# Loading an int32 mask matrix as it is, on another queue, in place of casting it to bf16 on the way

## The chip, the cores and the metric

One NeuronCore of a Trainium2 chip runs the program. The metric is the device time of one execution in microseconds; the median of several runs is compared.

## The reference

```python
# x0: (1024, 12500) int32 of 0 and 1; W: (12500, 16) float32
m = (x0 > 0).astype(W.dtype)
s = m @ W
q = m @ jnp.sum(W * W, axis=-1)
return 0.5 * (jnp.sum(s * s, axis=-1) - q)      # (1024,)
```

## The kernel before

The 12500 fields lie on the partitions. The host has laid them as 97 chunks of 128 fields (`CHUNKS`), a chunk being 128 partitions by 1024 columns (the batch, `BATCH`), and two rests of 64 and 32 rows (`LEFT_ROWS`) folded to 768 columns (`LEFT`), which come first. The matrix x_dram is int32, 51.25 MB. The first 92 chunks (`MAIN`) are processed in pairs (`PAIR`), the last five (`TAIL`) by groups of batch tiles (`TILE_GROUPS`): the tail of tiles 0 to 3, then of 4 and 5, of 6, and of 7, stored so by the host.

**Loads.** All loads of x are issued by GpSimd (POOL). Source int32 and destination bf16 differ, so each casts on the way. Two buffers of 14 chunks, x_half[0] (part of the tile x_first, behind the rests) and x_half[1], take turns: one load with the rests, three of 14 chunks, and then the list `BLOCKS`, whose entries are (buffer, first chunk in it, chunks): 14, 8, 6, 4 and 4. The tail comes in five pieces (`PIECES`: group, first chunk, chunks) into a free part of x_half[0] (`TAIL_AT`), the group of the last tile in 3 and 2 chunks. A load into a buffer waits on `mask_ready` until the masks of what lay there are made. W comes over SP's queue as w (99 x 16 f32 a partition, the rests' rows among them).

**Preparation.** VectorE splits w into three bf16 parts, and likewise -0.5 times the row sums of w squared (`q_half`), and puts both side by side in wq_parts: 3 x 17 columns a chunk, the moving operand of every product. The square w_sq is a product on GpSimd, L129.

**Masks and products.** VectorE compares each pair of chunks with 0 (`pair_mask`, L189, the comparison at L187) into one of two slots of masks, bf16. TensorE (L241) takes each 128 x 128 of a mask as its stationary operand against the 51 columns, 8 tiles a chunk, summed in PSUM over all chunks (acc, a bank for each tile). `mask_used` gives a slot back.

**Closing.** When the first seven tiles are complete (`acc_done` 1), `add_parts` adds the three parts of each; then of the last tile; then the sums of all are squared and halved, added up with the 17th column into y (L236), and stored by SP (L112).

Of the kernel before, what the change touches and what calls it, by code (L numbers as in the profile page):

```python
# [33 lines left out]
BLOCKS = [(0, 0, HALF), (1, 0, 8), (1, 8, 6), (0, 0, 4), (0, 4, 4)]  # L34
TAIL_AT = (0, 8)
# [8 lines left out]

PIECES = [(0, 0, 5), (1, 0, 5), (2, 0, 5), (3, 0, 3), (3, 3, 2)]


def build(nc: bass.Bass, x: bass.AP, W: bass.AP, out: bass.AP):
# [5 lines left out]
    with ExitStack() as ctx:  # L54
        def sb(name, shape, dt):
            return ctx.enter_context(nc.sbuf_tensor(name, shape, dt))

        def sem(name):
            return ctx.enter_context(nc.semaphore(name))

        x_first = sb("x_first", [P, LEFT + HALF * BATCH], BF16)
        x_left = x_first[:, 0:LEFT]
        x_half = [x_first[:, LEFT:LEFT + HALF * BATCH], sb("x_half1", [P, HALF * BATCH], BF16)]
        masks = sb("masks", [P, RING, PAIR * BATCH], BF16)
        mask_tail = sb("mask_tail", [P, TAIL * BATCH], BF16)
# [14 lines left out]
        w_squared = sem("w_squared")  # L80
        half_loaded = [sem(f"half_loaded{h}") for h in range(2)]
        block_loaded = [sem(f"block_loaded{n}") for n in range(len(BLOCKS))]
        piece_loaded = [sem(f"piece_loaded{n}") for n in range(len(PIECES))]
# [10 lines left out]
        PREP_STEPS = 10  # L94
        CLOSE_STEPS = 4

        def block_start(n):
            return 2 * TURNS * HALF + sum(k for _, _, k in BLOCKS[:n])

        def piece_place(n):  # L100

            g, c, k = PIECES[n]
            j, tiles = TILE_GROUPS[g]
            return (j * TAIL + c * tiles) * P, k * tiles * P
# [3 lines left out]
        @block.sync  # L108
        def _(sp):
            sp.dma_start(w[:, :, :], W).then_inc(w_loaded, 16)  # L110
            sp.wait_ge(close_done, CLOSE_STEPS)
            sp.dma_start(out, y[:, :]).then_inc(out_stored, 16)  # L112
            sp.wait_ge(out_stored, 16)

        @block.gpsimd
        def _(pool):

            def load_block(n):
                h, c, k = BLOCKS[n]
                at = LEFT + block_start(n) * BATCH  # L120
                pool.dma_start(x_half[h][:, c * BATCH:(c + k) * BATCH],  # L121
                             x[:, at:at + k * BATCH]).then_inc(block_loaded[n], 16)

            at = LEFT + HALF * BATCH
            pool.dma_start(x_first[:, :], x[:, 0:at]).then_inc(half_loaded[0], 16)  # L125
            for b in range(1, 2 * TURNS):
                if b == 2:
                    pool.wait_ge(w_loaded, 16)
                    nc.gpsimd.tensor_tensor(w_sq[:, :, :], w[:, :, :], w[:, :, :],  # L129
                                            ALU.mult).then_inc(w_squared, 1)  # L130
                if b >= 2:

                    pool.wait_ge(mask_ready, (b - 1) * HALF_PAIRS)
                at = LEFT + b * HALF * BATCH
                pool.dma_start(x_half[b % 2][:, :], x[:, at:at + HALF * BATCH]).then_inc(half_loaded[b % 2], 16)  # L135


            pool.wait_ge(mask_ready, (2 * TURNS - 1) * HALF_PAIRS)
            load_block(0)
            pool.wait_ge(mask_ready, 2 * TURNS * HALF_PAIRS)  # L140
            load_block(1)
            load_block(2)

            pool.wait_ge(mask_ready, (2 * TURNS + 1) * HALF_PAIRS)
            load_block(3)
            load_block(4)
            h, c = TAIL_AT
            for n in range(len(PIECES)):
                a, size = piece_place(n)
                at = LEFT + MAIN * BATCH + a  # L150
                pool.dma_start(x_half[h][:, c * BATCH + a:c * BATCH + a + size],  # L151
                             x[:, at:at + size]).then_inc(piece_loaded[n], 16)


        @block.vector
        def _(dve):

            def w_part(t):
                return wq_parts[:, :, t, 0:FACTORS]
# [5 lines left out]
            nc.vector.tensor_copy(w_part(0), w[:, :, :]).then_inc(prep_done, 1)  # L165
            dve.wait_ge(prep_done, 1)
            nc.vector.tensor_tensor(w_rest[:, :, :], w[:, :, :], w_part(0), ALU.subtract).then_inc(prep_done, 1)  # L167
            dve.wait_ge(prep_done, 2)
            nc.vector.tensor_copy(w_part(1), w_rest[:, :, :]).then_inc(prep_done, 1)  # L169
            dve.wait_ge(prep_done, 3)  # L170
            nc.vector.tensor_tensor(w_part(2), w_rest[:, :, :], w_part(1), ALU.subtract).then_inc(prep_done, 1)  # L171

            dve.wait_ge(w_squared, 1)
            nc.vector.tensor_reduce(q[:, :], w_sq[:, :, :], AX_X, ALU.add).then_inc(prep_done, 1)  # L174
            dve.wait_ge(prep_done, 5)
            nc.vector.tensor_scalar(q_half[:, :], q[:, :], -0.5, None, ALU.mult).then_inc(prep_done, 1)
            dve.wait_ge(prep_done, 6)
            nc.vector.tensor_copy(q_part(0), q_half[:, :]).then_inc(prep_done, 1)
            dve.wait_ge(prep_done, 7)
            nc.vector.tensor_tensor(q_rest[:, :], q_half[:, :], q_part(0), ALU.subtract).then_inc(prep_done, 1)  # L180
            dve.wait_ge(prep_done, 8)
            nc.vector.tensor_copy(q_part(1), q_rest[:, :]).then_inc(prep_done, 1)
            dve.wait_ge(prep_done, 9)
# [28 lines left out]
            def tail_mask(n):  # L212
                a, size = piece_place(n)
                h, c = TAIL_AT
                return make_mask(mask_tail[:, a:a + size], x_half[h][:, c * BATCH + a:c * BATCH + a + size])

            for n in range(len(PIECES)):
                dve.wait_ge(piece_loaded[n], 16)
                tail_mask(n).then_inc(tail_ready, 1)
# [11 lines left out]
            dve.wait_ge(close_done, 2)  # L231
            half = sums[:, :, 0:FACTORS]
            nc.vector.scalar_tensor_tensor(out=half, in0=half, scalar=0.5, in1=half, op0=ALU.mult,  # L233
                                           op1=ALU.mult).then_inc(close_done, 1)
            dve.wait_ge(close_done, 3)
# [3 lines left out]
        def _(pe):  # L239
# [4 lines left out]
            def weights_of(chunk):  # L244
                return wq_parts[:, bass.ds(chunk, 1), :, :].rearrange("p c t f -> p (c t f)")
# [24 lines left out]
            def tail_products(n):  # L270
                g, first, k = PIECES[n]
                j, tiles = TILE_GROUPS[g]
                a, _ = piece_place(n)
                pe.wait_ge(tail_ready, n + 1)
                for c in range(k):
                    for t in range(tiles):
                        at = a + (c * tiles + t) * P
                        last = product(j + t, mask_tail[:, at:at + P], weights_of(MAIN + first + c),
                                       stop=first + c == TAIL - 1)
                return last  # L280

            for n in range(len(PIECES)):
# [42 lines left out]
```

## Time and profile before

| | |
|---|---|
| median of 3 runs | 129.28 us (129.16 to 130.14) |
| profiled execution, its own time | 130.05 us |
| its span | 128.3 us |
| busy: TensorE, VectorE, GpSimd | 37.7, 46.5, 10.7 us |
| read from HBM | 52.06 MB |

The span is the time from the first to the last instruction that the profile shows; the execution's own time has 1.75 us around it. Busy times overlap each other. The profiled execution is one run, and need not be the median one.

### The profile page before, as it was taken

How to read it: one execution, taken by the hardware profiler on the slowest of the kernel's cores; microseconds unless marked ns; L12 is line 12 of the kernel's file. 1: busy time of each engine (PE TensorE's matmuls, PEld its weight loads, DVE VectorE, ACT ScalarE, POOL GpSimd, SP SyncE). 2: the span in 40 equal slices, each digit the busy share in tenths (PEclk: the TensorE clock that was granted, in tenths of full speed). 3: DMA queues.
4: the chain of work that ended last, by engine and by line, in shares of the span. 5: the costliest groups of instructions: out<-in, count | busy, mean ns of one | idle time of the engine just before them, and what ended most of it. 6: DMA issues, size and time to landing. Idle time of an engine off the chain costs nothing.

```text
span 128.3 us, 1923 instructions
## 1 busy us (share of the span) xinstructions
PE 37.7 (29%) x792; PEld 33.2 (26%) x792; DVE 46.5 (36%) x66; POOL 10.7 (8%) x19
## 2 busy tenths in 40 slices
PE   0000000188000870005810029300095090722461
PEld 0000000177000750004710028200085090622450
DVE  0299940276001760007700048200374250540453
POOL 4260000001000010000010000300003700000000
PEclk9999999999955586555685555955558655555555
DMA  4997989999989898979797979797999999999950
GB/s 113 291 283 160 264 188 232 206 232 197 241 188 250 179 250 179 259 170 259 170 268 170 259 170 259 170 259 170 225 220 204 216 203 217 210 212 211 205 87 1
DMA packets 2305, 26.45 MB, mean 206 GB/s; under 512 B 384, under 2 KB 768, under 8 KB 1152
## 3 DMA queue, kind: packets, MB, share of 16 engines
q0 software_dynamic: 2016, 25.63, 94.3%
q1 hardware_dynamic: 288, 0.82, 2.1%
q14 instruction: 1, 0.01, 0.0%
HBM read 52.06 MB, written 0.00 MB: 406 GB/s over the span
## 4 chain that ended last, share of the span: by engine, by line
DMA 79%; DVE 8%; PE 6%; issue 2%; POOL 2%; POOLq 0%; DVEq 0%; ACTq 0%
DMA x_first<-x_dram 79%; DVE masks L187 7%; PE acc L241 6%; POOL x_first L151 1%; POOL x_first L121 1%; DVE sums L222 0%; POOLq L54 0%; DVE mask_left L187 0%; DVE sums L233 0%; DVE y L236 0%; DVE mask_tail L187 0%; DVEq L202 0%; ACTq L54 0%
## 5 line engine op out<-in xcount | busy, mean ns | idle before, releaser
L241 PE MATMUL acc<-wq_parts,masks 128*128 x736 | 34.5, 214 | 61.2 <-DVE masks L187 60.2
L241 PEld LDWEIGHTS acc<-wq_parts,masks 128*128 128x128 bf16 x736 | 30.9, 115 | 64.9 <-issue 64.6
L187 DVE TENSOR_SCALAR masks<-x_first 128x2048 bf16<-128x2048 bf16 x25 | 16.9, 692 | 32.1 <-DMA x_first<-x_dram 28.2
L187 DVE TENSOR_SCALAR masks<-x_half 128x2048 bf16<-128x2048 bf16 x21 | 14.2, 694 | 32.1 <-DMA x_half<-x_dram 29.1
L241 PE MATMUL acc<-wq_parts,mask_left 64*128 64x51 bf16 (+1 forms) x16 | 0.6, 217 | 24.8 <-DVE mask_left L187 24.8
L241 PEld LDWEIGHTS acc<-wq_parts,mask_left 64*128 64x128 bf16 (+1 forms) x16 | 0.4, 109 | 24.8 <-issue 24.8
L121 POOL DMA_DIRECT2D x_first<-x_dram x3 | 1.6, 532 | 32.3 <-DVE masks L187 32.3
L165 DVE CAST wq_parts<-w 128x1584 bf16<-128x1584 f32 x1 | 1.8, 1802 | 5.5 <-DMA w<-W_dram 5.5
L187 DVE TENSOR_SCALAR mask_tail<-x_first 128x2560 bf16<-128x2560 bf16 (+4 forms) x5 | 2.1, 427 | 3.1 <-DMA x_first<-x_dram 2.8
L241 PE MATMUL acc<-wq_parts,mask_tail 128*128 128x51 bf16 x40 | 2.6, 222 | 1.8 <-DVE mask_tail L187 1.7
L129 POOL TENSOR_TENSOR w_sq<-w 128x1584 f32<-128x1584 f32 x1 | 2.8, 2822 | 3.1 <-DMA w<-W_dram 3.1
L187 DVE TENSOR_SCALAR mask_left<-x_first 128x768 bf16<-128x768 bf16 x1 | 0.4, 360 | 6.7 <-DMA x_first<-x_dram 6.7
L167 DVE TENSOR_TENSOR w_rest<-w,wq_parts 128x1584 f32<-128x1584 f32 x1 | 2.7, 2701 | 0.0
L151 POOL DMA_DIRECT2D x_first<-x_dram x5 | 2.7, 565 | 0.0
L241 PEld LDWEIGHTS acc<-wq_parts,mask_tail 128*128 128x128 bf16 x40 | 2.0, 119 | 2.4 <-DVE mask_tail L187 2.2
L135 POOL DMA_DIRECT2D x_first<-x_dram x1 | 0.6, 599 | 23.1 <-DVE masks L187 23.1
L121 POOL DMA_DIRECT2D x_half<-x_dram x2 | 1.1, 534 | 16.5 <-DVE masks L187 16.5
L135 POOL DMA_DIRECT2D x_half<-x_dram x2 | 1.1, 534 | 15.2 <-DVE masks L187 15.2
L171 DVE TENSOR_TENSOR wq_parts<-w_rest,wq_parts 128x1584 bf16<-128x1584 f32 x1 | 1.8, 1807 | 0.0
L169 DVE CAST wq_parts<-w_rest 128x1584 bf16<-128x1584 f32 x1 | 1.8, 1805 | 0.0
L174 DVE TENSOR_REDUCE q<-w_sq 128x99 f32<-128x1584 f32 x1 | 1.8, 1794 | 0.0
L125 POOL DMA_DIRECT2D x_first<-x_dram x1 | 0.7, 677 | 0.8 <-ACTq L54 0.8
(12 smaller groups left out, 3.6 us busy)
## 6 DMA issues: line engine op xcount, KB each, us to landing
x_half<-x_dram POOLq DMA_DIRECT2D x2, 3584.0 KB, 33.5
x_first<-x_dram POOLq DMA_DIRECT2D x2, 3584.0 KB, 27.1
x_first<-x_dram POOLq DMA_DIRECT2D x1, 3776.0 KB, 23.0
x_half<-x_dram POOLq DMA_DIRECT2D x1, 2048.0 KB, 20.4
x_first<-x_dram POOLq DMA_DIRECT2D x2, 1024.0 KB, 17.8
x_half<-x_dram POOLq DMA_DIRECT2D x1, 1536.0 KB, 27.1
w<-W_dram SPq DMA_DIRECT2D x1, 792.0 KB, 4.7
x_first<-x_dram POOLq DMA_DIRECT2D x1, 640.0 KB, 22.5
```

Source lines behind the costliest of these rows:

```text
L121: pool.dma_start(x_half[h][:, c * BATCH:(c + k) * BATCH], x[:, at:at + k * BATCH]).then_inc(block_loaded[n], 16)
L125: pool.dma_start(x_first[:, :], x[:, 0:at]).then_inc(half_loaded[0], 16)
L129: nc.gpsimd.tensor_tensor(w_sq[:, :, :], w[:, :, :], w[:, :, :], ALU.mult).then_inc(w_squared, 1)
L135: pool.dma_start(x_half[b % 2][:, :], x[:, at:at + HALF * BATCH]).then_inc(half_loaded[b % 2], 16)
L151: pool.dma_start(x_half[h][:, c * BATCH + a:c * BATCH + a + size], x[:, at:at + size]).then_inc(piece_loaded[n], 16)
L165: nc.vector.tensor_copy(w_part(0), w[:, :, :]).then_inc(prep_done, 1)
L167: nc.vector.tensor_tensor(w_rest[:, :, :], w[:, :, :], w_part(0), ALU.subtract).then_inc(prep_done, 1)
L169: nc.vector.tensor_copy(w_part(1), w_rest[:, :, :]).then_inc(prep_done, 1)
L171: nc.vector.tensor_tensor(w_part(2), w_rest[:, :, :], w_part(1), ALU.subtract).then_inc(prep_done, 1)
L174: nc.vector.tensor_reduce(q[:, :], w_sq[:, :, :], AX_X, ALU.add).then_inc(prep_done, 1)
L187: return nc.vector.tensor_scalar(dst, src, 0.0, None, ALU.is_gt)
L241: return nc.tensor.matmul(acc[:, j, 0:PARTS * COLS], mask, weights, start=start, stop=stop, skip_group_check=True)
```

## The change

All loads move to SP's queue and keep int32: x_first and x_half1 are int32 tiles of twice the bytes, rows of up to 60 KB a partition. The loads after the four big ones are 14, 10, 8 and 4 chunks; the tail has a tile of its own, x_tail, int32, and comes in four loads, one a group of tiles. The masks are made from int32. The square of w is a VectorE instruction between the first cast and the subtraction. GpSimd has no instructions of the kernel left. The closing is spread between the last masks: tiles 0 to 3 are added and squared ahead of the masks of tiles 6 and 7, then tiles 4 to 6 and 7 are added, and squared together.

```diff
-BLOCKS = [(0, 0, HALF), (1, 0, 8), (1, 8, 6), (0, 0, 4), (0, 4, 4)]
-TAIL_AT = (0, 8)
+BLOCKS = [(0, 0, HALF), (1, 0, 10), (0, 0, 8), (1, 10, 4)]
...
-PIECES = [(0, 0, 5), (1, 0, 5), (2, 0, 5), (3, 0, 3), (3, 3, 2)]
...
-        x_first = sb("x_first", [P, LEFT + HALF * BATCH], BF16)
+        x_first = sb("x_first", [P, LEFT + HALF * BATCH], I32)
         x_left = x_first[:, 0:LEFT]
-        x_half = [x_first[:, LEFT:LEFT + HALF * BATCH], sb("x_half1", [P, HALF * BATCH], BF16)]
+        x_half = [x_first[:, LEFT:LEFT + HALF * BATCH], sb("x_half1", [P, HALF * BATCH], I32)]
         masks = sb("masks", [P, RING, PAIR * BATCH], BF16)
+        x_tail = sb("x_tail", [P, TAIL * BATCH], I32)
...
             sp.dma_start(w[:, :, :], W).then_inc(w_loaded, 16)
+            at = LEFT + HALF * BATCH
+            sp.dma_start(x_first[:, :], x[:, 0:at]).then_inc(half_loaded[0], 16)
+            for b in range(1, 2 * TURNS):
+                if b >= 2:
+
+                    sp.wait_ge(mask_ready, (b - 1) * HALF_PAIRS)
+                at = LEFT + b * HALF * BATCH
+                sp.dma_start(x_half[b % 2][:, :], x[:, at:at + HALF * BATCH]).then_inc(half_loaded[b % 2], 16)
+
+
+            sp.wait_ge(mask_ready, (2 * TURNS - 1) * HALF_PAIRS)
+            load_block(0)
+            sp.wait_ge(mask_ready, 2 * TURNS * HALF_PAIRS)
+            load_block(1)
+            sp.wait_ge(mask_ready, (2 * TURNS + 1) * HALF_PAIRS)
+            load_block(2)
+            load_block(3)
+            for g in range(len(TILE_GROUPS)):
+                a, size = group_place(g)
+                at = LEFT + MAIN * BATCH + a
+                sp.dma_start(x_tail[:, a:a + size], x[:, at:at + size]).then_inc(group_loaded[g], 16)
...
-        @block.gpsimd
-        def _(pool):
...
             nc.vector.tensor_copy(w_part(0), w[:, :, :]).then_inc(prep_done, 1)
+            nc.vector.tensor_tensor(w_sq[:, :, :], w[:, :, :], w[:, :, :], ALU.mult).then_inc(prep_done, 1)
...
+            tail_mask(0)
+            tail_mask(1)
             dve.wait_ge(acc_done, 1)
-            add_parts(0, TILES - 1).then_inc(close_done, 1)
+            add_parts(0, 4).then_inc(close_done, 1)
+            tail_mask(2)
+            dve.wait_ge(close_done, 1)
+            half_square(0, 4).then_inc(close_done, 1)
+            tail_mask(3)
             dve.wait_ge(acc_done, 2)
-            add_parts(TILES - 1, 1).then_inc(close_done, 1)
...
+            add_parts(4, 3).then_inc(close_done, 1)
+            dve.wait_ge(acc_done, 3)
+            add_parts(7, 1).then_inc(close_done, 1)
+            dve.wait_ge(close_done, 4)
+            half_square(4, 4).then_inc(close_done, 1)
+            dve.wait_ge(close_done, 5)
             nc.vector.tensor_reduce(y[:, :], sums[:, :, :], AX_X, ALU.add).then_inc(close_done, 1)
...
-            for n in range(len(PIECES)):
-                last = tail_products(n)
-                if n == 2 or n == len(PIECES) - 1:
+            for g, (first, tiles) in enumerate(TILE_GROUPS):
+                a, _ = group_place(g)
+                pe.wait_ge(tail_ready, g + 1)
+                for c in range(TAIL):
+                    for t in range(tiles):
+                        at = a + (c * tiles + t) * P
+                        last = product(first + t, mask_tail[:, at:at + P], weights_of(MAIN + c),
+                                       stop=c == TAIL - 1)
+                if g != 1:
```

## Rows read from the trace of the kernel before

**Rows 1.** The page: the chain that ended last, by engine, and what was read.
```profile
HBM read 52.06 MB, written 0.00 MB: 406 GB/s over the span
...
DMA 79%; DVE 8%; PE 6%; issue 2%; POOL 2%; POOLq 0%; DVEq 0%; ACTq 0%
```

**Rows 2.** The same chain in order of time: start us, duration us, what.
```profile
1.23 23.03 DMA x_first<-x_dram
...
29.55 0.89 PE acc L241 x16
...
31.45 26.64 DMA x_first<-x_dram
...
64.28 27.66 DMA x_first<-x_dram
...
101.30 23.62 DMA x_first<-x_dram
```

**Rows 3.** Windows, one stretch: from, to, length; busy of each engine; PE clock, DMA share, GB/s written.
```profile
58.09:91.93 33.84, 10.09 (x224) 8.90 (x224) 9.52 (x14) 1.58 (x3) 0.60 1.01 217
```

**Rows 4.** Timeline around the second load: start, duration, instruction, idle time before.
```profile
41.29 1.29 DVE L187 TENSOR_SCALAR masks<-x_half 128x2048 bf16<-128x2048 bf16 x2 [10.14 <-DMA x_half<-x_dram]
...
44.80 2.19 DVE L187 TENSOR_SCALAR masks<-x_half 128x2048 bf16<-128x2048 bf16 x3 [0.32 <-PE acc L241]
```

**Rows 5.** DMA queues from 2.8 to 4.1 us: packets, MB, share of 16 engines.
```profile
q1 hardware_dynamic: 80, 0.51, 98.2%
```

**Rows 6.** Timeline of the last load of four chunks, the tail and the closing.
```profile
118.68 1.29 DVE L187 TENSOR_SCALAR masks<-x_first 128x2048 bf16<-128x2048 bf16 x2 [3.54 <-DMA x_first<-x_dram]
...
121.74 0.83 DVE L187 TENSOR_SCALAR mask_tail<-x_first 128x2560 bf16<-128x2560 bf16 x1 [1.77 <-DMA x_first<-x_dram]
...
122.62 1.05 PE L241 MATMUL acc<-wq_parts,mask_tail 128*128 128x51 bf16 x20 [1.53 <-DVE mask_tail L187]
123.30 0.49 DVE L187 TENSOR_SCALAR mask_tail<-x_first 128x1280 bf16<-128x1280 bf16 x1 [0.73 <-DMA x_first<-x_dram]
...
124.59 0.57 DVE L187 TENSOR_SCALAR mask_tail<-x_first 128x384 bf16<-128x384 bf16 x2
125.08 0.66 DVE L222 TENSOR_REDUCE sums<-acc 128x119 f32<-128x357 f32 x2
...
126.10 0.29 DVE L236 TENSOR_REDUCE y<-sums 128x8 f32<-128x136 f32 x1
```

**Rows 7.** Timeline of the start.
```profile
0.74 0.38 SPq L110 DMA_DIRECT2D w<-W_dram  x1
...
5.51 1.80 DVE L165 CAST wq_parts<-w 128x1584 bf16<-128x1584 f32 x1 [5.51 <-DMA w<-W_dram]
...
16.96 0.61 DVE L184 TENSOR_TENSOR wq_parts<-q_rest,wq_parts 128x99 bf16<-128x99 f32 x1
```

**Rows 8.** Windows of the first rows and of the last: columns as in rows 3.
```profile
1.70:2.80 1.10, 0.00 (x0) 0.00 (x0) 0.00 (x0) 0.74 (x2) 1.00 1.00 202
...
123.45:124.90 1.45, 1.22 (x21) 0.81 (x17) 0.93 (x3) 0.00 (x0) 0.50 0.14 20
```

**Rows 9.** Groups by shape: line, engine, instruction, count | busy us, mean ns | idle before.
```profile
L187 DVE TENSOR_SCALAR masks<-x_first 128x2048 bf16<-128x2048 bf16 x25 | 16.9, 692 | 32.1 <-DMA x_first<-x_dram 28.2 <-PE acc L241 3.9
...
L167 DVE TENSOR_TENSOR w_rest<-w,wq_parts 128x1584 f32<-128x1584 f32 x1 | 2.7, 2701 | 0.0
...
L222 DVE TENSOR_REDUCE sums<-acc 128x119 f32<-128x357 f32 x1 | 0.5, 522 | 0.0
...
L233 DVE SCALAR_TENSOR_TENSOR sums<-sums 128x128 f32<-128x128 f32 x1 | 0.3, 292 | 0.0
...
L176 DVE TENSOR_SCALAR q_half<-q 128x99 f32<-128x99 f32 x1 | 0.2, 211 | 0.0
L222 DVE TENSOR_REDUCE sums<-acc 128x17 f32<-128x51 f32 x1 | 0.2, 211 | 0.0
```

More of the change, by code:

```diff
@@ L79, in build @@
         w_loaded = sem("w_loaded")
-        w_squared = sem("w_squared")
         half_loaded = [sem(f"half_loaded{h}") for h in range(2)]
         block_loaded = [sem(f"block_loaded{n}") for n in range(len(BLOCKS))]
-        piece_loaded = [sem(f"piece_loaded{n}") for n in range(len(PIECES))]
+        group_loaded = [sem(f"group_loaded{g}") for g in range(len(TILE_GROUPS))]
         prep_done = sem("prep_done")
@@ L92, in build, with group_place @@
         out_stored = sem("out_stored")
-        PREP_STEPS = 10
-        CLOSE_STEPS = 4
+        PREP_STEPS = 11
+        CLOSE_STEPS = 6
         def block_start(n):
             return 2 * TURNS * HALF + sum(k for _, _, k in BLOCKS[:n])
-        def piece_place(n):
-            g, c, k = PIECES[n]
+        def group_place(g):
             j, tiles = TILE_GROUPS[g]
-            return (j * TAIL + c * tiles) * P, k * tiles * P
+            return j * TAIL * P, tiles * TAIL * P
         block = ctx.enter_context(nc.Block())
@@ L113, in _ @@
             sp.wait_ge(out_stored, 16)
-        @block.gpsimd
-        def _(pool):
[L118 to L147, printed above, removed]
-            for n in range(len(PIECES)):
[L149 to L152, printed above, removed]
         @block.vector
@@ L210, in _, with tail_mask @@
                     pair_mask(k % RING, h, c + n * PAIR)
[L212 to L219, printed above, removed]
+            def tail_mask(g):
+                a, size = group_place(g)
+                dve.wait_ge(group_loaded[g], 16)
+                make_mask(mask_tail[:, a:a + size], x_tail[:, a:a + size]).then_inc(tail_ready, 1)
             def add_parts(j, k):
@@ L225, in add_parts, with half_square @@
                     AX_X, ALU.add)
-            dve.wait_ge(acc_done, 1)
-            add_parts(0, TILES - 1).then_inc(close_done, 1)
-            dve.wait_ge(acc_done, 2)
-            add_parts(TILES - 1, 1).then_inc(close_done, 1)
[L231 to L235, printed above, removed]
+            def half_square(j, k):
+                half = sums[:, j:j + k, 0:FACTORS]
+                return nc.vector.scalar_tensor_tensor(out=half, in0=half, scalar=0.5, in1=half, op0=ALU.mult,
+                                                      op1=ALU.mult)
+            tail_mask(0)
+            tail_mask(1)
+            dve.wait_ge(acc_done, 1)
+            add_parts(0, 4).then_inc(close_done, 1)
[3 more added lines that the diff above has]
+            tail_mask(3)
+            dve.wait_ge(acc_done, 2)
+            add_parts(4, 3).then_inc(close_done, 1)
[4 more added lines that the diff above has]
+            dve.wait_ge(close_done, 5)
             nc.vector.tensor_reduce(y[:, :], sums[:, :, :], AX_X, ALU.add).then_inc(close_done, 1)
@@ L268, in _ @@
                     last.then_inc(mask_used, 1)
[L270 to L275, printed above, removed]
+            for g, (first, tiles) in enumerate(TILE_GROUPS):
+                a, _ = group_place(g)
+                pe.wait_ge(tail_ready, g + 1)
+                for c in range(TAIL):
                     for t in range(tiles):
                         at = a + (c * tiles + t) * P
[L278 to L282, printed above, removed]
-                last = tail_products(n)
-                if n == 2 or n == len(PIECES) - 1:
+                        last = product(first + t, mask_tail[:, at:at + P], weights_of(MAIN + c),
+                                       stop=c == TAIL - 1)
+                if g != 1:
                     last.then_inc(acc_done, 1)
```

20 lines of the change are left out of this document (12 added, 8 removed).

## The prediction

> **What bounds the kernel now.** I read the chain of waits first: 79% of the span is DMA x_first<-x_dram [rows 1]. In order of time it is three long transfers with short pieces of work between: one lands at 24.26 (23.03 us), one at 58.09, one at 91.93, and the last at 124.91 [rows 2]. The 16 DMA engines never pause between these: their share is 1.01 in each steady stretch [rows 3]. A load of 14 chunks reads 14 x 1024 x 4 B x 128 = 7.34 MB of int32 and two of them take 58.09 to 91.93, 33.84 us, or 434 GB/s read, 217 GB/s written as bf16 [rows 3]. So the bound is the int32 side of the loads, and the change leaves all 52.06 MB of reads [rows 1] as they are.
>
> VectorE and TensorE have slack. After a landing seven pairs of masks come in some 6 us (41.29 to 47.0, 2.19 us for the last three), and ahead of them the engine had waited 10.14 us for the load [rows 4]. Their speed counts in two places: at the end behind the last load, and where a buffer must be freed in time.
>
> **Part 1, the load as a plain int32 copy on SP's queue.** Reads stay equal, writes double from 217 to 434 GB/s. No stretch of the trace has these engines writing 434 GB/s for long. The only plain copy is w on SP's queue, 792 KB in rows of 6336 B; in the stretch where it runs alone the engines are 98.2% busy and move 390 GB/s [rows 5]. The casting queue itself loses rate on short rows: the tail piece of 655 KB (5120 B read a row) came 1.57 us after the one ahead (masks at 121.74 and 123.30, less DVE's 0.01), 417 GB/s, while the piece of 1.31 MB came in 3.06 (118.68 to 121.74), 428 [rows 6]. So short rows cost a fixed few ns each: 1.57 less 1.51 (0.655 MB at 434) is 0.06 us for 8 rows per engine. I therefore lay w's lower rate on its short rows and start-up, and take 434 GB/s for rows of 57 KB. Bounds: no difference, and w's 390 for all 51.25 MB of x, 131.4 against 118.1 us, 13.3 us more. For fixed costs of rows I add 0.1 us: 12 loads at 0.01 more each, as w's rows look a little dearer.
>
> **Part 2, the start.** w is issued at 0.74 in both kernels, x_first behind it; it moves from POOL to SP, behind w's issue of 0.38 us [rows 7]. Through 2.8 to 4.1 us the queue of x moved nothing [rows 5], so x began where w's rows ended, and starts no earlier on SP. But from w's landing (5.51 less 0.05, say 5.45) to x_first's at 24.26 are 18.8 us [rows 2, 7], and 7.73 MB at 434 GB/s take 17.8. At the other end an engine lags too: through 123.45 to 124.90 the engines' share is only 0.14 [rows 8], one or two of 16 still at work. As two loads take 33.83 us (24.26 to 58.09) and 33.84 (58.09 to 91.93) [rows 2], this lag of some 1.4 us is one delay of the start carried to the end, and not a slower engine. Of the 1.0 us that x_first loses I let all go, since GpSimd's issues, its product w_sq and the second queue, which the trace has in these microseconds, are gone. Bounds: nothing (whatever stalls the first rows comes back), and 2.9 us: w too lands at 5.45, where 0.81 MB from 1.70 at 434 GB/s would be there at 3.6, 1.9 more. I take the 1.0 because the profiled run is itself 0.77 over the median of the runs (130.05 against 129.28), which looks like such a stall that usual runs lack.
>
> The Trainium skill ("DMA: Bandwidth & Descriptors", Latency and other measured facts) says that loads issued by GpSimd usually find two of the engines slower, by contention at its descriptor ring, and those of the sync queue do not. By it the last landing would drift away from the others through the kernel and the change would take the whole drift back. The even 33.83 and 33.84 us [rows 2] speak against a drift; what it would give is the lag of 1.4 us in place of 1.0, hardly another time, and it counts within the forecast.
>
> **Part 3, masks from int32.** From bf16 a mask of 2048 takes 0.692 us [rows 9], of 2560 0.83 [rows 6]: 0.26 ns an element and 0.16 us on top. No row has an int32 source. Nearest is q_half, the same operation with 4-byte operands, 99 elements in 0.211: (0.211 - 0.16) / 99 = 0.52 ns an element. The other end is a 4-byte cast to strided bf16, 1584 in 1.80 us [rows 7], 1.04 ns an element beside the same 0.16. I take 0.52, since it is the same operation on dense operands: 1.23 us a pair, with 2.29 as the upper end and 0.69 as the lower. The 46 masks cost 25 us more of VectorE, in stretches that wait for DMA. A pair of matmuls takes 0.89 [rows 2], so VectorE sets the pace at 1.23, and seven pairs take 8.6 us in place of 6.
>
> Who waits for this? A load into a buffer is issued when its masks are made. For the loads of 14 chunks that is 8.6 us after a landing, with the next load of 16.9 under way: hidden by 8 us. The tightest is the load of 8 chunks: issued 8.6 us after the fifth load of 14 lands, begun about 1 us later (w: issued at 0.74, moving at 1.70), 9.7, while the load of 10 chunks keeps the queue to 12.05, its first engines to some 1.7 less, 10.3. Hidden with 0.6 us; were it late, each us counts whole. The load of 4 chunks and the four groups follow on SP without a wait. POOL's queue is left empty by the move, so nobody is behind it there; on SP only the store of y stands behind the loads, and it waits for the end anyway. Masks of the load of 8 (4.9 us) end as the 4 chunks land 4.83 later, and those end 2.5 us on, 0.5 before the first group, 3.06 after: hidden, barely.
>
> **Part 4, w_sq on VectorE.** One more product of two f32 operands, 1584 long: w_rest's took 2.70 [rows 9]; POOL's goes. The preparation ended at 17.57 [rows 7] and ends 1.7 to 2.7 later, about 20, and x_first lands at 23: 3 us of cover. If x_first landed at 20 it would count in full.
>
> **Part 5, the end.** Before: from the first group's mask at 121.74 to y's end at 126.39 are 4.65 us [rows 6]. After, from the same point, on VectorE: mask of 2560 at 0.52, 1.49; mask of 1280, to 2.32. TensorE begins at 1.54 (before: 122.57 to 122.62), 20 products in 1.05 to 2.59 [rows 6]. add_parts over four tiles, 204 elements: from 0.522 for 357 and 0.211 for 51 [rows 9], 1.02 ns an element, so 0.37, from 2.62 to 2.99. Mask of 640, 0.49, to 3.48. Half square of 64, from 0.292 for 128 less 64 ns, 0.23, to 3.71. Last mask 0.49, to 4.20. Before, the last masks ended at 125.16 and, two products later, the last add (0.21, to 125.74) began at 125.53: 0.37; with five products, at 0.053 each, 0.53: 4.73. In that gap add_parts for tiles 4 to 6 fits (0.32). Then 0.21, 0.25 and 0.32 (gaps of 0.03 in them): 5.5. The groups land 1.55, 2.3 and 3.1 us after the first, each ahead of its mask, so the end hangs on VectorE and no more on the last landing. Against 4.65: 0.85 more. The bound from below is the old mask price: of the masks of 2560, 640 and 640 on this path 1.49 + 0.49 + 0.49 become 0.83 + 0.33 + 0.33, 1.0 less, which leaves about -0.15; from above 1.04 ns an element, 2.0 us more. What becomes earlier (closing of four tiles) is worth little: the last tile's path is what ends.
>
> **Sum** against the profiled run's own 130.05 (span 128.3 and 1.75 around it): +0.1 rows, -1.0 start, +0.85 end = 130.0. That is 0.6% over the median of 129.28 of the three runs, which is the number the result will be held against. What a measurement of this kernel can tell from no change is about 1%.
>
> **Rivals.**
> (a) VectorE takes int32 at 1.04 ns an element: for it the cast's row above, against it q_half. A pair then takes 2.29, the 46 pairs 105.5 us from 24.3 + 1, to 130.8; tail masks of 5120 elements, 6.0; closing 2; store 1.9: span 140.7, about 142.4. It decides from 2.41 us a pair of chunks (16.9 / 7) less the latency of a load; slower by 10%. 4%.
> (b) Plain copies keep w's 390 GB/s: for it the only row of such a copy, against it the short rows' cost: 130.0 + 13.3 = 143.3. A loss of 1% for the doubled writes would be 1.2 us. 6% for all of it.
> (c) The start gives nothing back: the same stall, or another engine's, in usual runs: 130.05 + 0.1 + 0.85 = 131.0, 1.3% slower than the median. For it: the first rows of w are slow too, without GpSimd. 17%.
> (d) The start becomes even altogether, w's part too: 131.0 - 2.9 = 128.1, 0.9% faster. Against it: w runs as before. 8%.
> The forecast itself (129.4 to 130.6) has 65%.
>
> **How the numbers follow.** The likeliest is 130.0. The range reaches from (d)'s better half, 128.5, to beyond (c), 131.9, with room for a loss of 1% in the rate; it leaves out (a), (b) and half of (d), some 14%. Slower by over 1% is above 130.57: (a), (b), most of (c) and the upper edge of the forecast, 0.28. Faster by over 1% is below 127.99: half of (d) and what I don't see, 0.05. Within 1%: 0.67.
>
> **What the profile after should show.** Masks of 2048 at 1.23 us; intervals between landings of 14 chunks at 16.9; DMA at 434 GB/s; x_first's landing at about 23.3 in place of 24.26; no idle DMA slice before the first group; first group's mask to y's end 5.5 us, in which VectorE is the last released. Wrong would make it: a lower rate in the steady slices, a gap ahead of the load of 8 chunks, or a first landing as late as before.

## The result and the profile after

Eight executions of the changed kernel have a median of 130.79 us (130.57 to 131.33), eight of the kernel before 129.55 (129.16 to 130.14). The ratio is 1.0089, with an interval from 1.0064 to 1.0115: slower by 0.9%, a small difference but clear of noise. Measured again on another chip (e11 below) it was 1.0065 [1.0039, 1.0091]. The profiled execution took 130.76 us with a span of 129.0, against 130.05 and 128.3 before. In one kernel below, e7, seven of 13 executions took over 1.5% more than its fastest; ratios leave such executions out, medians do not.

The profile's page first: DMA still fills the 16 DMA engines, and VectorE has gone from 36 to 55% busy.

```profile
span 129.0 us, 1919 instructions
...
PE 43.0 (33%) x792; PEld 36.2 (28%) x792; DVE 71.0 (55%) x68; POOL 0.2 (0%) x4
...
q1 hardware_dynamic: 2016, 52.07, 94.6%
q14 instruction: 1, 0.01, 0.0%
HBM read 52.06 MB, written 0.00 MB: 404 GB/s over the span
```

What reads like a footnote, one transfer of the queue for instructions (q14), will turn out to be the largest term: a piece of an engine's program, fetched from memory while the kernel runs. It is called the fetch below. The chain of waits in order of time (start, duration, what) answers to [rows 2]:

```profile
1.16 21.99 DMA x_first<-x_dram
...
32.39 24.64 DMA x_first<-x_dram
...
65.27 25.65 DMA x_first<-x_dram
...
90.95 8.10 DVE masks L171 x7
...
99.92 21.98 DMA x_tail<-x_dram
```

x_first lands at 23.15, 1.11 us earlier than the 24.26 of [rows 2]; two loads of 14 chunks take 33.88 (23.15 to 57.03) and 33.89 (57.04 to 90.93), where they took 33.83. So at 90.93 the changed kernel is 1.0 us ahead. At the first group of the tail it is 0.18 behind, by the timeline that answers to [rows 6] (start, duration, instruction, idle time before):

```profile
99.07 0.33 SPq L109 DMA_DIRECT2D x_first<-x_dram  x1
...
103.07 5.80 DVE L171 TENSOR_SCALAR masks<-x_half 128x2048 bf16<-128x2048 int32 x5 [4.03 <-DMA x_half<-x_dram]
...
113.96 4.65 DVE L171 TENSOR_SCALAR masks<-x_first 128x2048 bf16<-128x2048 int32 x4 [5.10 <-DMA x_first<-x_dram]
...
118.80 2.36 DVE L171 TENSOR_SCALAR masks<-x_half 128x2048 bf16<-128x2048 int32 x2 [0.18 <-DMA x_half<-x_dram]
...
121.92 2.43 DVE L171 TENSOR_SCALAR mask_tail<-x_tail 128x2560 bf16<-128x2560 int32 x2 [0.76 <-DMA x_tail<-x_dram]
...
126.86 0.29 DVE L228 TENSOR_REDUCE y<-sums 128x8 f32<-128x136 f32 x1
```

The load of 8 chunks lands 10.89 us behind the load of 10 (103.07 to 113.96), though its 4.19 MB take 9.67 at 434 GB/s. That is 1.2 us, and nothing in the prediction's sum stood for it. From the first group's mask (121.92) to y's end (127.15) are 5.23, against 4.65 in [rows 6]. Together: -1.11 at the start, +0.10 over the big loads, +1.19 from there to the tail and +0.58 in the end make +0.76; y ends at 127.15 in place of 126.39.

The costs of the parts, by shape (count | busy, mean ns | idle before), answer to [rows 9]:

```profile
L171 DVE TENSOR_SCALAR masks<-x_first 128x2048 bf16<-128x2048 int32 x25 | 28.9, 1224 | 23.3 <-DMA x_first<-x_dram 22.7
...
L152 DVE TENSOR_TENSOR w_rest<-w,wq_parts 128x1584 f32<-128x1584 f32 x1 | 1.8, 1801 | 0.0
L150 DVE TENSOR_TENSOR w_sq<-w 128x1584 f32<-128x1584 f32 x1 | 1.8, 1798 | 0.0
...
L202 DVE TENSOR_REDUCE sums<-acc 128x68 f32<-128x204 f32 x1 | 0.4, 370 | 0.2 <-PE acc L233 0.2
```

The int32 mask is 1224 ns, the estimate 1.23; add_parts over four tiles 370, the estimate 0.37.

### The profile page after: what moved, and what is told of

The parts are those of the page before. It is cut to its first block, busy times and chain, and to the rows that moved or that the text cites. A ratio compares the mean times of both kernels' runs of the same rounds, so it can differ in the third digit from the quotient of the medians.

```text
span 129.0 us, 1919 instructions
## 1 busy us (share of the span) xinstructions
PE 43.0 (33%) x792; PEld 36.2 (28%) x792; DVE 71.0 (55%) x68; POOL 0.2 (0%) x4
## 4 chain that ended last, share of the span: by engine, by line
DMA 73%; DVE 17%; PE 4%; issue 3%; SPq 1%; DVEq 0%
DMA x_first<-x_dram 56%; DMA x_tail<-x_dram 17%; DVE masks L171 14%; PE acc L233 4%; DVE mask_tail L171 2%; SPq L109 1%; DVE sums L202 0%; DVE mask_left L171 0%; SPq L112 0%; DVE sums L209 0%; DVE y L228 0%; DVEq L186 0%
## 5 line engine op out<-in xcount | busy, mean ns | idle before, releaser
L233 PE MATMUL acc<-wq_parts,masks 128*128 x736 | 40.1, 222 | 57.6 <-DVE masks L171 57.6
L233 PEld LDWEIGHTS acc<-wq_parts,masks 128*128 128x128 bf16 x736 | 33.9, 120 | 63.8 <-issue 63.8
L171 DVE TENSOR_SCALAR masks<-x_first 128x2048 bf16<-128x2048 int32 x25 | 28.9, 1224 | 23.3 <-DMA x_first<-x_dram 22.7
L171 DVE TENSOR_SCALAR masks<-x_half 128x2048 bf16<-128x2048 int32 x21 | 24.3, 1224 | 20.9 <-DMA x_half<-x_dram 20.9
L171 DVE TENSOR_SCALAR mask_tail<-x_tail 128x640 bf16<-128x640 int32 (+2 forms) x4 | 3.3, 822 | 0.9 <-DMA x_tail<-x_dram 0.8
L171 DVE TENSOR_SCALAR mask_left<-x_first 128x768 bf16<-128x768 int32 x1 | 0.6, 560 | 5.1 <-DMA x_first<-x_dram 5.1
L152 DVE TENSOR_TENSOR w_rest<-w,wq_parts 128x1584 f32<-128x1584 f32 x1 | 1.8, 1801 | 0.0
L150 DVE TENSOR_TENSOR w_sq<-w 128x1584 f32<-128x1584 f32 x1 | 1.8, 1798 | 0.0
L202 DVE TENSOR_REDUCE sums<-acc 128x68 f32<-128x204 f32 (+2 forms) x3 | 0.9, 299 | 0.4 <-PE acc L233 0.4
L168 DVE TENSOR_TENSOR wq_parts<-q_rest,wq_parts 128x99 bf16<-128x99 f32 x1 | 0.6, 605 | 0.0
```

The costliest lines, as they stand in the source:

```text
L150: nc.vector.tensor_tensor(w_sq[:, :, :], w[:, :, :], w[:, :, :], ALU.mult).then_inc(prep_done, 1)
L202: return nc.vector.tensor_reduce(sums[:, j:j + k, :], acc[:, j:j + k, 0:PARTS * COLS].rearrange("p j (t f) -> p j f t", t=PARTS), AX_X, AL ...
L233: return nc.tensor.matmul(acc[:, j, 0:PARTS * COLS], mask, weights, start=start, stop=stop, skip_group_check=True)
```

## The experiments

The question that the profile leaves is the 1.2 us at the load of 8 chunks. Two theories stood first: a burst (six DMA issues of SP within 2.8 us, 99.1 to 101.8), and a late issue (the load of 8 is issued only 2.8 us before the engines come to it). Two more kernels, e3 and e4, ask which half of the change costs time at all. Each kernel was compared with the kernel before on its own chip (e1 to e4 on one, e5 to e8 on a second, e9 to e11 on a third, e12 on a fourth), so ratios may be compared down the table, medians only within a chip. The last column is of one profiled execution each.

| kernel | median us | ratio to before, interval | first group's mask, y's end |
|---|---|---|---|
| e1_tail_spaced | 130.73 | 1.0060 [1.0038, 1.0082] | 121.99, 127.22 |
| e2_issue_early | 130.58 | 1.0044 [1.0026, 1.0062] | 121.61, 126.84 |
| e3_cast_new_shape | 129.84 | 1.0000 [0.9977, 1.0024] | 121.06, 125.84 |
| e4_before_square_vec | 129.70 | 0.9987 [0.9967, 1.0008] | 121.21, 125.87 |
| e5_lead_4us | 130.50 | 1.0040 [1.0018, 1.0061] | 121.54, 126.77 |
| e6_lead_1us | 130.55 | 1.0056 [1.0029, 1.0082] | 121.70, 126.93 |
| e7_tail_cast | 132.32 | 1.0081 [1.0039, 1.0123] | 123.64, 129.35 |
| e8_rolled_masks | 130.72 | 1.0061 [1.0038, 1.0084] | 121.61, 126.84 |
| e9_three_turns_int32 | 129.62 | 0.9991 [0.9974, 1.0009] | 120.66, 125.90 |
| e10_three_turns_cast | 129.42 | 0.9976 [0.9951, 1.0001] | 121.96, 126.61 |
| e11_changed_again | 130.59 | 1.0065 [1.0039, 1.0091] | 121.78, 127.01 |
| e12_smaller_loads | 129.84 | 1.0017 [0.9986, 1.0048] | 120.14 (a group of two tiles), 126.01 |

**The tail's issues spread (e1).**

```diff
             for g in range(len(TILE_GROUPS)):
+                sp.wait_ge(mask_ready, (2 * TURNS + 1) * HALF_PAIRS + 1 + g)
                 a, size = group_place(g)
```

> The changed kernel, with the four loads of the tail issued later, one for each of the first four pairs of masks of the load of 10 chunks (about 104 to 109 us), in place of right behind the load of 4 chunks (99.9 to 101.8). Question: why did the load of 8 chunks land 10.9 us after the load of 10, where 4.19 MB at 434 GB/s take 9.7? Burst theory: six issues on SP within 2.8 us slow the rows that move in those microseconds; here the first two remain alone, so the load of 8 lands 9.7 to 10.0 after the load of 10, the time falls by about 1 us to 129.8, and at most a few tenths reappear at 104 to 109. Late-issue theory: the load of 8 is issued too near the moment at which the engines run out of the load of 10, and its first rows are held up by that; nothing changes, 10.9 and 130.8.

The load of 8 landed 10.82 behind the load of 10 (103.23 to 114.05), and the time stayed (1.0060, the changed kernel 1.0065 to 1.0089). The burst theory is out.

**The load of 8 issued earlier (e2).**

```diff
+            sp.wait_ge(mask_ready, 2 * TURNS * HALF_PAIRS + BLOCKS[2][2] // PAIR)
+            load_block(2)
             sp.wait_ge(mask_ready, (2 * TURNS + 1) * HALF_PAIRS)
-            load_block(2)
             load_block(3)
```

> The changed kernel, with the load of 8 chunks issued when the first four pairs of masks of the last load of 14 are made (its 8 chunks lie in the place of those), about 95.6 us in place of 99.07; the load of 4 and the tail stay where they are, 99.1 to 101.5. Late-issue theory: the load of 8 has 6 us ahead of its start, lands 9.7 after the load of 10, and the time falls by 1.0 to 129.8. Burst theory: the other five issues still fall at 99 to 101.5, so the rows that move at 101 to 103 are still slow, the load of 8 (or of 10) still loses 0.8 to 1.2 us, and the time stays at 130.6 to 130.8.

Its timeline, same columns as above:

```profile
102.93 5.80 DVE L172 TENSOR_SCALAR masks<-x_half 128x2048 bf16<-128x2048 int32 x5 [4.04 <-DMA x_half<-x_dram]
112.64 4.65 DVE L172 TENSOR_SCALAR masks<-x_first 128x2048 bf16<-128x2048 int32 x4 [3.91 <-DMA x_first<-x_dram]
118.51 2.36 DVE L172 TENSOR_SCALAR masks<-x_half 128x2048 bf16<-128x2048 int32 x2 [1.22 <-DMA x_half<-x_dram]
```

The load of 8 now lands in 9.71, as the late-issue theory wanted; but the gain is not there, since the load of 4 behind it takes 5.87 where 4.83 is its bytes' time. From the load of 10 to the load of 4 it is 15.58, against 15.73 in the changed kernel. The loss had not gone, it had moved to the next load. A reader who looks at one interval alone would have called this a proof.

**The same blocks and closing, but loads cast by GpSimd (e3), and the kernel before with the square on VectorE (e4).**

```diff
-        x_first = sb("x_first", [P, LEFT + HALF * BATCH], I32)
+        x_first = sb("x_first", [P, LEFT + HALF * BATCH], BF16)
...
-        x_tail = sb("x_tail", [P, TAIL * BATCH], I32)
+        x_tail = sb("x_tail", [P, TAIL * BATCH], BF16)
...
-            sp.dma_start(x_first[:, :], x[:, 0:at]).then_inc(half_loaded[0], 16)
+            pool.dma_start(x_first[:, :], x[:, 0:at]).then_inc(half_loaded[0], 16)
```

> The changed kernel with its blocks, its tail groups, its closing and its square on VectorE, but with the loads of x issued by GpSimd and cast to bf16 as before. Theory: the dearer masks (int32 1.22 against 0.69 us a pair) and the queue are what costs; here the first group's mask to y's end is about 4.3 to 4.5 us (5.24 with int32 masks, 4.65 in the kernel before), the load of 8 lands 9.7 after the load of 10 since this queue showed no such stall before, and the time is 129.2 to 129.4, as the kernel before or 0.2 faster. Rival: the spread closing and the coarser tail (one load of five chunks for the last tile) cost the time; then it is 130.2 or more.

> The kernel before with one edit: the square of w on VectorE in place of GpSimd. The prediction gave 1.0 us of the start back because GpSimd's issues, its product and the second queue were gone. If it is the product: x_first lands at 23.2 in place of 24.26, and the time is 128.5 to 128.9. If it is the casting queue itself, or a stall that comes in some runs only: the first landing stays between 23.5 and 24.3 and the time within 0.3 of the kernel before.

e3 is as fast as the kernel before (1.0000), so the new blocks, the coarser tail, the spread closing and the square on VectorE cost nothing together; its end takes 4.78, more than expected, since there the last mask waits 0.35 for the last landing. The change's cost is in int32 and its queue; which of the two, e3 does not tell, since it takes both back at once. e4 leaves the time within noise (0.9987), though its profile has x_first landed at 23.27, a microsecond before the 24.26 of [rows 2]. Its timeline also shows the first sign of the cause (columns as above):

```profile
107.89 1.30 DVE L184 TENSOR_SCALAR masks<-x_half 128x2048 bf16<-128x2048 bf16 x2 [4.09 <-DMA x_half<-x_dram]
113.30 1.29 DVE L184 TENSOR_SCALAR masks<-x_first 128x2048 bf16<-128x2048 bf16 x2 [2.96 <-DMA x_first<-x_dram]
```

A load of 4 chunks took 5.41 here. In the kernel before it took 4.91:

```profile
108.94 1.29 DVE L187 TENSOR_SCALAR masks<-x_half 128x2048 bf16<-128x2048 bf16 x2 [4.06 <-DMA x_half<-x_dram]
...
113.85 1.29 DVE L187 TENSOR_SCALAR masks<-x_first 128x2048 bf16<-128x2048 bf16 x2 [2.46 <-DMA x_first<-x_dram]
```

In that stretch lies e4's one late fetch, at 108.18. e3 has one as well, at 111.05, and there its load of 8 took 10.15, 0.5 more than its bytes:

```profile
102.98 1.30 DVE L174 TENSOR_SCALAR masks<-x_half 128x2048 bf16<-128x2048 bf16 x2 [6.43 <-DMA x_half<-x_dram]
...
113.13 1.30 DVE L174 TENSOR_SCALAR masks<-x_first 128x2048 bf16<-128x2048 bf16 x2 [5.95 <-DMA x_first<-x_dram]
```

**The lead in two steps (e5, e6).** e5 issues the load of 8 after six of the seven pairs (97.7 us, 4 us of lead), e6 only when the products of those seven are done (100.1, 1.8 us of lead). The edit of e6:

```diff
+            sp.wait_ge(mask_used, (2 * TURNS + 1) * HALF_PAIRS + len(LEFT_ROWS))
             load_block(2)
             load_block(3)
```

> The changed kernel, with the load of 8 chunks issued after six of the seven pairs of masks of the last load of 14, about 97.9 us: 4.0 us ahead of the moment (about 101.9) at which the engines come to it. With 2.8 us of lead (the changed kernel) it landed 10.9 after the load of 10, with 6.4 us of lead 9.71, which is the time of its bytes. If the hold-up is a matter of lead, it lies between: 9.7 to 10.4. If it was a chance of that one execution, 9.7 or 10.9 with no order in it.

> The changed kernel, with the load of 8 chunks (and all behind it on SP) issued only when the products of the last load of 14 are done, about 1.0 us later than in the changed kernel, at 100.1: 1.8 us of lead. By the theory of the late issue the hold-up grows by about the 1.0 us taken: the load of 8 lands 11.5 to 12.1 after the load of 10, and the time is about 131.5. If the 1.2 us hung on something else at that place, it stays at 10.9 and 130.8.

With 4 us of lead the load of 8 took 9.71, and with 1.8 us 9.73, not 11.5 or more. The timeline of e6:

```profile
103.04 5.80 DVE L172 TENSOR_SCALAR masks<-x_half 128x2048 bf16<-128x2048 int32 x5 [4.04 <-DMA x_half<-x_dram]
...
112.77 4.65 DVE L172 TENSOR_SCALAR masks<-x_first 128x2048 bf16<-128x2048 int32 x4 [3.92 <-DMA x_first<-x_dram]
```

So the late-issue theory falls as the cause of the 1.2 us. In e5 and e6 the load of 4 took 5.87 and 5.84, as in e2.

**The tail cast on the other queue, with the load of 8 issued as early as in e2 (e7).**

```diff
+        @block.gpsimd
+        def _(pool):
+            pool.wait_ge(mask_ready, (2 * TURNS + 1) * HALF_PAIRS + BLOCKS[1][2] // PAIR + 2)
+            for g in range(len(TILE_GROUPS)):
...
+                pool.dma_start(x_tail[:, a:a + size], x[:, at:at + size]).then_inc(group_loaded[g], 16)
```

> The changed kernel with the load of 8 issued early (95.5 us) and the tail's four groups cast to bf16 by GpSimd's loads, issued after the second pair of masks of the load of 8; all else int32 on SP. If the dearer masks are what lengthens the end, then from the first group's mask to y's end it is 4.8 us (as with all loads cast) in place of 5.24, and the time 130.1. Rival: two queues share the engines, the load of 4 chunks lands later than 4.9 behind the load of 8, since rows of the tail go between, its masks and products come last, and the time is 130.6 or more.

The expected gain did not come: the ratio is 1.0081 [1.0039, 1.0123], that of e2, which differs from e7 in the tail alone, 1.0044 [1.0026, 1.0062]. Its one profile is of an execution of 134.01 us, 1.7 over its median, so its late first group (4.88 behind the load of 4) tells nothing of the usual ones, and the price of the masks at the end could not be had from it.

**Shorter code, that was longer (e8).** By now all traces had one thing in common in the stretch that loses: one transfer of 8192 B of the instruction queue. In the changed kernel, from 112.4 to 113.4 us (packets, MB, share of 16 engines):

```profile
q1 hardware_dynamic: 28, 0.39, 95.3%
q14 instruction: 1, 0.01, 1.9%
```

The fetch begins at 112.57, ahead of the landing of the load of 8 (by its bytes 112.74), and so in e1 and e11. In e2, e5 and e6 it begins at 112.76, 112.72 and 112.86, some 0.1 us behind the landings of the load of 8 at 112.64, 112.58 and 112.77, and there the load of 4 is late. So which load loses follows from the side of the landing on which the fetch falls, and not from the lead of its issue.

e8 has e2's early issue and writes the masks of the last four loads as loops of two pairs.

```diff
+                with dve.Fori(0, pairs // RING, 1) as turn:
+                    for n in range(RING):
+                        dve.wait_ge(mask_used, turn * RING + (k + n + 1))
+                        src = x_half[h][:, bass.ds(turn * (RING * PAIR * BATCH) + (c + n * PAIR) * BATCH, PAIR * BATCH)]
+                        make_mask(masks[:, (k + n) % RING, :], src).then_inc(mask_ready, 1)
```

> The changed kernel with the load of 8 issued early, and with VectorE's masks of the last four block loads written as loops of two pairs in place of 16 unrolled ones. In every trace one transfer of 8192 B of the instruction queue falls into this part (at 112.76 us in the kernel with the early issue), and there the last engine falls back: the load of 4 lands 5.87 behind the load of 8 in place of 4.87. If it is VectorE's code that is fetched, the shorter code needs no fetch there, the load of 4 lands 4.87 behind, and the time falls from 130.6 to 129.7. Rival: the fetch is of another engine's code, or the lag has another cause; then one transfer stays and the time is 130.6.

The expectation failed, and what happened helps. VectorE ran 155 instructions in place of 111, counted with those for addresses and loops; that its stored program grew too is inferred. The fetch came sooner, between 106.9 and 108.9 us:

```profile
q1 hardware_dynamic: 22, 0.72, 85.5%
q14 instruction: 1, 0.01, 1.0%
```

With it the loss moved back to the load of 8, which landed 10.71 behind the load of 10:

```profile
103.22 5.91 DVE L172 TENSOR_SCALAR masks<-x_half 128x2048 bf16 x5 [3.77 <-DMA x_half<-x_dram]
...
113.93 4.78 DVE L172 TENSOR_SCALAR masks<-x_first 128x2048 bf16 x4 [4.80 <-DMA x_first<-x_dram]
```

The first group is at 121.61 as in e2. Only VectorE's code differs between e2 and e8, and the fetch moved from 112.76 to 107.29 with it, so it is this engine's code that is fetched.

The single packets of the traces show what the fetch does. In the changed kernel it holds one DMA engine for 0.31 us, and the packet of x that starts as it ends takes 1152 ns, where others of its 16 KB take 611. In e2 it is 0.33 us and 1273 ns, in e8 0.33 us and 1876 ns for a packet of 32 KB that otherwise takes 1213. So one engine loses 0.85 to 1.0 us at a fetch. With cast loads the fetch takes 0.32 us as well, but the packet behind it only 0.21 us more than others: 838 ns against 625 in e4, 1439 against 1227 in e3. That is 0.53 us, the 0.5 of e3 and e4.

**Fewer instructions on VectorE (e9, e10), and the changed kernel again (e11).**

```diff
-TURNS = 2
+TURNS = 3
-BLOCKS = [(0, 0, HALF), (1, 0, 10), (0, 0, 8), (1, 10, 4)]
+BLOCKS = [(0, 0, 4), (0, 4, 4)]
...
```

The last two loads of e9 and the tail are issued together. e10 is e4 with the same three turns and two loads of 4.

> The changed kernel with three turns of the loop over both buffers (six loads of 14 chunks) and then two loads of 4 in place of two turns and 14, 10, 8 and 4: 4 unrolled masks in VectorE's program in place of 18. Six kernels so far have one transfer of 8192 B of the instruction queue late in the run, and in the int32 ones the loads around it lose 0.9 to 1.0 us on the last engine, wherever it falls (load of 8 or of 4). Rolling the masks with computed addresses made the program longer, and the transfer came earlier, at 107.3, not later. Fetch theory: with a program 14 instructions shorter there is no such transfer late in the run, every load lands in the time of its bytes, and the time falls by 0.9 to 129.7. Rival: the lag comes of the switch from few big to several small loads; then it stays, with 130.5 or more. The earlier theory of a short lead of the issue is dropped already: with 1.8 us of lead the load of 8 lost nothing.

> The kernel before with the square on VectorE and the same three turns and two loads of 4, tail pieces as before, all cast on GpSimd's queue. Fetch theory: the late instruction transfer is gone here too; it cost the last engine 0.5 us (5.41 in place of 4.91 for a load of 4), so the time is about 129.2, 0.5 under the kernel with the square on VectorE, and 0.6 to 0.8 under the kernel before. Rival: nothing gained, 129.7 to 130.0.

> The changed kernel as it is, beside the others on the same chip, to have its ratio and a second profile of it. Fetch theory: one instruction transfer late in the run, and the loads of 8 and of 4 together take 15.6 us from the load of 10 on its last engine, as in four variants, where their bytes take 14.6; 130.6 to 130.8. If the division of the loss was of that one execution, the load of 8 may have it or the load of 4.

In e9 the queue of the loads stands alone from 100 to 114 us (first line below), and in every stretch up to the closing; the only late fetch is at 127.4, behind the issue of the store:

```profile
q1 hardware_dynamic: 273, 5.91, 98.5%
```

and its tail begins almost a microsecond sooner:

```profile
120.66 2.42 DVE L167 TENSOR_SCALAR mask_tail<-x_tail 128x2560 bf16<-128x2560 int32 x2
...
125.61 0.29 DVE L224 TENSOR_REDUCE y<-sums 128x8 f32<-128x136 f32 x1
```

120.66 against 121.61 in e2 and 121.78 in e11; 129.62 us against e11's 130.59 on the same chip, 0.97 less. The masks ahead of the group end at 120.66 too, so VectorE may hold it back there. e9 also changes the sizes of the loads and issues the last ones sooner. That the switch from big to small loads costs the microsecond is refuted, since e9 keeps such a switch (14, 4, 4) and loses nothing. The earlier issue is in e2 as well: counted from x_first's mask (23.05 in e9, 23.02 in e2) the first group's comes after 97.61 us in e9 and 98.59 in e2, 0.98 less. By the ratios (0.9991 against 1.0044, on two chips) it is 0.5%, some 0.7 us. e11 has both numbers of the changed kernel again (10.76 for the load of 8, 103.09 to 113.85; x_first at 23.16). e10 is the fastest in the median, 129.42, 0.9976 [0.9951, 1.0001]: the expected direction, not clear of noise. Its profiled execution has x_first landed only at 24.5.

**A version to beat both (e12).** e9 with loads of 10 chunks in four turns, then 8 and 4, and the tail's first group in two (the edit is shown against e9; that of the closing is left out).

```diff
-HALF = 14
-TURNS = 3
-BLOCKS = [(0, 0, 4), (0, 4, 4)]
-TILE_GROUPS = [(0, 4), (4, 2), (6, 1), (7, 1)]
+HALF = 10
+TURNS = 4
+BLOCKS = [(0, 0, 8), (1, 0, 4)]
+TILE_GROUPS = [(0, 2), (2, 2), (4, 2), (6, 1), (7, 1)]
...
```

> A try at a version that beats both: the int32 kernel of three turns (129.62), now with loads of 10 chunks in four turns, then 8 and 4, so that VectorE has made the last masks before the tail lands, and the tail's first group of four tiles in two groups of two, each closed as early as it can be. Fetch theory: VectorE's program stays short, so no instruction transfer before the closing. Two more loads cost 0.05 each. The end: from the landing of tiles 2 and 3 to y's end 5.0 to 5.1 in place of 5.26 from the first group's landing, bounded below by the last landing 3.2 later with 1.8 of mask, products and closing behind it. Together 129.4 to 129.6. Rival: the end is bound by VectorE's count of instructions, and three more of them eat the gain, 129.7 to 129.9.

129.84, not better. There was no fetch before 129 us; yet the load of 4 took 5.36 behind the load of 8, 0.5 more than its bytes:

```profile
112.50 4.65 DVE L168 TENSOR_SCALAR masks<-x_first 128x2048 bf16<-128x2048 int32 x4 [3.82 <-DMA x_first<-x_dram]
117.86 2.36 DVE L168 TENSOR_SCALAR masks<-x_half 128x2048 bf16<-128x2048 int32 x2 [0.71 <-DMA x_half<-x_dram]
```

It had been issued at 108.71, 2.8 us before the engines came to it, the same lead as that of the load of 8 in the changed kernel. The packets show a hold-up beside the fetch: here first packets of the load of 4 took up to 1284 ns in place of 611. In the changed kernel, e1 and e11 some 16 to 20 packets of 32 KB behind 101.7 us took 1.3 to 2.4 us in place of 1.21, in e6 (1.8 us of lead) only four did, 1.6 at most, and with 4 us and more (e2, e5) none. There it cost next to nothing at the tail: from x_first's mask to the first group's it is 98.75 us in the changed kernel and 98.60 in e11, against 98.59 in e2. Why it weighs more in e12 stays open.

## Why the prediction was right, and where not

The time, its direction and its range held: 130.0 forecast as 0.6% slower, 130.79 and 0.9% measured. That it came so near, and on the right side, is in part luck: a term of 1.2 us was missing. Against the profiled run the sum said 0.05 less and the profiles say 0.71 more (130.76 against 130.05); the 0.6% came of holding it against the median, 0.77 lower. Step by step:

- **What bounds it.** Right. The loads keep 434 GB/s as int32 too: 33.88 and 33.89 us for two loads, 0.05 more than before. So w's low rate, rival (b), is not that of the queue; short rows and the start are what is left for it. The 0.1 us for the fixed cost of 12 loads is of the right size: 0.10 was measured over four loads of 14 alone.
- **The start, -1.0.** In the pair of profiles it is -1.11. But the reason given was only in part right. It is not the product w_sq (e10, with the square on VectorE, has x_first at 24.5), and it is not always there: of four profiles with cast loads x_first landed at 24.26, 24.5, 23.27 and 23.20, in the nine with the int32 first load of 14 chunks (the changed kernel, e1, e2, e5 to e9, e11) at 22.96 to 23.31. In the kernel before one engine is done with x_first at 23.98, the next to last at 23.25; one of its first packets took 3.57 us in place of 2.24. The casting queue sometimes starts with such a delayed engine; the other did not in any of these. That also shows in the spread of twelve runs each on one chip: 129.38 to 130.59 with cast loads (e3), 130.42 to 130.75 with int32 ones (e2). The gain should be smaller in the median than against that one profile, as the prediction supposed from the 0.77 between them; no run measures it alone.
- **Masks from int32.** Right: 1.224 us by the row of q_half; rival (a) is out. Seven pairs took 8.1 us and not 8.6, since each mask begins some 0.08 before the one ahead of it ends. Hiding them worked as well: no load waited for a buffer long enough to leave the engines without work, though the load of 8, issued 2.8 us ahead, had the slow first packets named at e12.
- **w_sq on VectorE.** Right in kind, too dear in size: 1.80 us, not up to 2.70. The 2.70 of [rows 9] began at 7.35, and until 8.38 GpSimd worked on its product of the same tile:

```profile
5.56 2.82 POOL L129 TENSOR_TENSOR w_sq<-w 128x1584 f32<-128x1584 f32 x1 [3.12 <-DMA w<-W_dram]
```

w_rest itself takes 1.80 now. The preparation ends at 18.1, 5 us ahead of x_first.
- **The end, +0.85.** The term that was mis-sized: measured 5.23 less 4.65, 0.58. The durations were right to 0.02; but on VectorE masks and adds overlap by about 0.1 at each seam, and the walk put them end to end. The order is the walk's: the add of tiles 0 to 3 comes ahead of the mask of tile 6, their square between the masks of tiles 6 and 7.
- **The missing term.** The step that failed is "hidden with 0.6 us" and the sum's silence on everything between the big loads and the tail. The load was hidden; but +1.19 us came in there, about 1.0 of it from VectorE's instruction fetch. It lies in both kernels, but not at the same price. In int32 kernels the last engine falls back by about 1.0 (e9 against e11: 0.97 in time), in cast ones by 0.5 (e4's load of 4). In the profiled run of before it cost nothing visible: the load of 4 around its fetch took 4.83, 118.68 less 113.85, its bytes' time. From 115 to 117 us there:

```profile
q0 software_dynamic: 61, 0.39, 93.9%
q14 instruction: 1, 0.01, 1.0%
```

The packet behind this fetch took 838 ns in place of 625, as in e4, so one engine did lose its 0.5 us; as the landing did not move, it was not the one that landed last. So before had hidden the fetch behind the lag of its start; the change took that lag away and paid for the fetch instead. That an engine's lag shelters smaller delays of others is worked out from intervals and packets, not shown by an experiment of its own.
- **Queues.** The Trainium skill ("DMA: Bandwidth & Descriptors", Latency and other measured facts) says that two of the engines are usually slower under GpSimd's loads, and calls the contention at the descriptor ring its best guess of a cause. By that rule the last landing would drift; this case's trace does not agree, as the intervals of before are even, 33.83 and 33.84 us. The casting loads did have the larger start lag in two of four profiles, and it stayed what it was.
- **Rivals.** (c), no gain at the start, gave 131.0 and is nearer the measured median than the forecast, but for another reason than it named: the start did gain, and the fetch took it; (d) did not come.

What stays open: why the packet behind the fetch is held up by 0.54 to 0.66 us with int32 loads and by 0.21 with cast ones; whether that is the type or the queue, since no plain int32 load was issued by GpSimd; the 0.5 us in e12; and the exact price of the int32 masks at the end (5.23 against 4.78 in e3, where the last landing bounds it too: at least 0.45).

## What to carry to other kernels

Each of the 16 DMA engines carries a share of every load, and a load lands with the last of them. A delay of one engine stayed here for as long as loads followed without a pause (the lag of the start, about 1.0 us at 24.26, was still there at 91.93): compare sums of intervals over several loads, not one interval, before naming a cause. A short row in the DMA section, such as one transfer of the instruction queue, was worth a microsecond where it fell among loads that fill the engines; a shorter program for VectorE (more turns of a loop with fixed addresses, not computed addresses) took it away. With it (e9) the int32 kernel was as fast as the one before, 0.9991, and no faster. Casting while loading cost no rate here, and made the masks at the end cheaper.

## What the runs showed of the hardware

- One fetch of 8192 B for VectorE's code, 0.2 to 0.4% of the bytes of the load it falls on, cost 0.97 us with int32 rows of 16 KB and more (e11 less e9; 0.98 between the traces of e2 and e9, some 0.7 by their ratios), and set the landing back by 0.5 us with cast ones (e3, e4). It took 0.31 to 0.33 us itself; the packet behind it took 0.54 to 0.66 us more than others in the int32 kernels, and 0.21 more in the cast ones.
- In the traces with a load issued 1.8 to 2.8 us before the engines came to it (the changed kernel, e1, e6, e11, e12), its first packets were slow, up to about twice their time; with 4 us and more (e2, e5) none was.
- Plain int32 loads of 57 KB rows and casting loads of the same source run at the same rate, 434 GB/s read (33.88 and 33.84 us for two loads), though the former write twice as much.
- A VectorE comparison with an int32 source and a bf16 result takes 1224 ns for 2048 elements, against 692 from bf16.
- A VectorE instruction with two f32 tiles of 1584 took 2.70 us with GpSimd's product of the same tile beside it for 1.03 us, and 1.80 without; the cast of one tile, which ran beside that product from 5.56 to its own end, took 1.80 either way.
